# Graph transformer: attention over blocks of 125 nodes, taken two blocks at a time

### What is the reference?

```python
h = jnp.maximum(_layernorm(x, axis=-1), 0.0)
h = h @ Wn + bn
for l in range(4):
    Q = h @ WQ[l] + bQ[l]; K = h @ WK[l] + bK[l]; V = h @ WV[l] + bV[l]
    scores = jnp.sum(Q[dst] * K[src], axis=-1) / sqrt(128)
    seg_max = jax.ops.segment_max(scores, dst, num_segments=3125)
    e = jnp.exp(scores - seg_max[dst])
    attn = e / jax.ops.segment_sum(e, dst, num_segments=3125)[dst]
    messages = jax.ops.segment_sum(attn[:, None] * V[src], dst, num_segments=3125)
    h = _layernorm(h + messages @ WO[l] + bO[l], ln_g[l], ln_b[l])
x = x + h @ Wout + bout
```

### What was edited?

Blocks are taken in pairs, two blocks and their 250 target nodes at a time, in 13 units of two source tiles (the last of one); the odd block 24 stands alone in 7 chunks of up to four tiles. The turned weights of both blocks lie side by side and are now the moving operand, 250 columns of 32-bit numbers; the tile of values is the stationary one. The result is the messages with features on the partitions, which is the form that the product with WO needs, so the turning of the messages is gone. All copies of turned tiles are done by ScalarE. The sum of the weights is no longer a column of the product: ScalarE sums while it takes the exponential, and VectorE adds the 7 partial sums. The division is put off until after the product with WO, where it is one operation for each tile, joined with the addition of h. Scores are made 17 chunks ahead. The row buffers grow from two to four; x gives its memory for one of them, is stored to DRAM ahead of the layers (with bout already added) and loaded again in the last layer's second part.

```diff
+    UNITS, PAIR_CHUNKS, AHEAD = (NT + 1) // 2, 2 * NC, 3
+    LAST_PAIR = NT // 2
...
-        x, h, ident, msg_mem = G["x"], G["h"], G["ident"], G["agg"]
-        msg = msg_mem[0:T, 0:NT * D].rearrange("p (t d) -> p t d", d=D)
+        x, h, ident, agg = G["x"], G["h"], G["ident"], G["agg"]
         cols = sbo("cols3", [128, N])
-        work = sbo("work3", [T, NT, D])
+        q_mem = sbo("q_mem", [128, NT * D])
+        q, work = q_mem[:, 0:N], q_mem[0:T, :].rearrange("p (t d) -> p t d", d=D)
+        spare = agg[0:T, 0:NT * D].rearrange("p (t d) -> p t d", d=D)
+        row = [x[:, :, :].rearrange("p t d -> p (t d)")[:, 0:N], agg[0:T, 0:N], *(sbo(f"arow{k}", [T, N])[:, :] for k in range(2))]
+        wcol = [sbo(f"awcol{k}", [T, 2, 2 * T]) for k in range(T_BANKS)]
+        den = sbo("den3", [T, NT])
...
-        q = sbo("q", [D, N])
         k_high = sbo("k_high", [D, N + 1], FP32R)
         k_low = sbo("k_low", [D, N + 1], FP32R)
-        vals = sbo("vals3", [T, NT, D + 1])
+        vals = sbo("vals3", [T, NT, D])
...
+                    sp.wait_ge(x_made, 1)
+                    load_rows(sp, G["x_dram"], x[:, :, :].rearrange("p t d -> p (t d)"), loaded)
+                    sp.wait_ge(loaded, 128 + LANDED)
...
+                    dve.wait_ge(first_in, 16 * 3)
+                    dve.tensor_tensor(x[:, :, :], x[:, :, :], bout[:, :].unsqueeze(1).broadcast_to([T, NT, D]), ALU.add).then_inc(x_made, 1)
...
+                    single = lambda P: isinstance(P, int) and P == LAST_PAIR
+                    units = lambda P: range(NC if single(P) else UNITS)
+                    tiles = lambda P, u: tiles_of(u) if single(P) else range(2 * u, min(2 * u + 2, NT))
+                    slot = lambda P, e, u: (UNITS * e + u) % T_BANKS
+                    exists = lambda P, half: not isinstance(P, int) or 2 * P + half < NT
+                    chunk_of = lambda t: next(c for c in range(NC) if t in tiles_of(c))
+                    def ahead(P, e, u, act_on):
+                        for k in ((0, 1) if u == 0 else (u + 1,)):
+                            g = k + AHEAD
+                            to, f = (P + 1, 1 - e) if g < PAIR_CHUNKS else (P + 2, e)
+                            half, c = divmod(g % PAIR_CHUNKS, NC)
+                            if exists(to, half):
+                                act_on(to, f, half, c)
+                    def first(act_on, chunks=PAIR_CHUNKS + AHEAD):
+                        for g in range(chunks):
+                            P, (half, c) = g // PAIR_CHUNKS, divmod(g % PAIR_CHUNKS, NC)
+                            act_on(P, P, half, c)
...
                                                      start=(n == 0), stop=(n == len(terms) - 1))
                                 last.then_inc(scores_ready, 1)
...
-                                    last = pe.matmul(sum_ps[p][:, :], wcol[c % T_BANKS][:, j * T:(j + 1) * T], vals[:, t, :],
...
+                            def turn(P, e, u):
+                                ts = tiles(P, u)
+                                halves = 1 if single(P) else 2
+                                pe.wait_ge(exp_done, (2 * P + halves - 1) * NC + (chunk_of(ts[-1]) + 1))
+                                if u >= T_BANKS:
+                                    pe.wait_ge(copied, P * UNITS + (u - T_BANKS + 1 + UNITS))
+                                else:
+                                    before = UNITS + u - T_BANKS if e else max(k for k in range(UNITS) if slot(0, 1, k) == u)
+                                    pe.wait_ge(copied, P * UNITS + (before + 1))
+                                for j, t in enumerate(ts):
+                                    for half in range(halves):
+                                        at = (halves * j + half) * T
+                                        last = pe.transpose(turned_ps[slot(P, e, u)][:, at:at + T], row[2 * e + half][:, t * T:(t + 1) * T], ident[0:T, 0:T])
+                                last.then_inc(turned_ready, 1)
...
+                            def weigh(P, e, u):
+                                if u == 0:
+                                    pe.wait_ge(sum_read, P + 1)
+                                pe.wait_ge(copied, P * UNITS + (u + 1 + UNITS))
+                                wide = T if single(P) else 2 * T
+                                weights = operand(P, e, u)
+                                for j, t in enumerate(tiles(P, u)):
+                                    last = pe.matmul(sum_ps[e][:, 0:wide], vals[:, t, :], weights[:, j, :], start=(t == 0), stop=(t == NT - 1))
+                                if u == units(P)[-1]:
                                     last.then_inc(sum_ready, 1)
...
+                            def step(P, e):
+                                for u in units(P):
+                                    if not single(P):
+                                        ahead(P, e, u, scores)
+                                    turn(P, e, u)
+                                    if u:
+                                        weigh(P, e, u - 1)
+                                weigh(P, e, units(P)[-1])
+                            first(scores)
+                            after_pairs(pe, step)
                         @block.scalar
                         def _(act):
...
+                            act.sem_inc(copied, UNITS)
                             act.preload_act_table(ACT.Exp)
...
+                            def exponential(P, e, half, c):
+                                b, k = 2 * P + half, 2 * e + half
                                 if c == 0:
                                     act.wait_ge(max_done, b + 1)
+                                    act.wait_ge(sum_read, P + 1)
...
                                 a, z = CHUNKS[c]
...
-                                        turned.copy(act, "act", b, c - 1, bank[(c - 1) % T_BANKS], wcol[(c - 1) % T_BANKS])
...
-                                turned.copy(act, "act", b, 5, bank[5 % T_BANKS], wcol[5 % T_BANKS])
...
+                                act.activation(row[k][:, a:z], row[k][:, a:z], ACT.Exp, bias=neg[k][:, :],
+                                               accum_out=expsum[k][:, c:c + 1]).then_inc(exp_done, 1)
+                            def step(P, e):
+                                for u in units(P):
+                                    act.wait_ge(turned_ready, P * UNITS + (u + 1 + 2 * UNITS))
+                                    act.activation(operand(P, e, u), turned(P, e, u), ACT.Copy).then_inc(copied, 1)
+                                    if single(P):
+                                        continue
+                                    for c in ((u + 2,) if u < 3 else (5, 6) if u == 3 else ()):
+                                        exponential(P, e, 1, c)
+                                    if 4 <= u < 4 + NC:
+                                        exponential(P + 1, 1 - e, 0, u - 4)
+                                    if u >= 4 + NC and exists(P + 1, 1):
+                                        exponential(P + 1, 1 - e, 1, u - 4 - NC)
+                            first(exponential, NC + 2)
+                            after_pairs(act, step)
                         @block.vector
                         def _(dve):
...
                             dve.sem_inc(scores_read, NC)
                             dve.sem_inc(sum_read, 2)
...
+                            def maximum(P, e, half, c):
                                 a, z = CHUNKS[c]
+                                b, k = 2 * P + half, 2 * e + half
                                 if c == 0:
...
+                                    dve.wait_ge(bias_in[half], 16 * P + 16)
+                                dve.wait_ge(turned_ready, P * UNITS + ((z // T - 1) // 2 + 1))
                                 dve.wait_ge(scores_ready, b * NC + (c + 1))
...
                                 if c == NC - 1:
                                     dve.wait_ge(scores_read, b * NC + 2 * NC)
...
-                                dve.reciprocal(inv[p][:, :], sum_ps[p][:, D:D + 1]).then_inc(inv_done, 1)
...
-                                dve.tensor_scalar(msg[:, bass.ds(b, 1), :], sum_ps[p][:, 0:D].unsqueeze(1), inv[p][:, :],
...
-                                        turned.copy(dve, "dve", b, c, bank[c % T_BANKS], wcol[c % T_BANKS])
...
+                            def finish(P, e):
+                                for half in range(1 if single(P) else 2):
+                                    b, k = 2 * P + half, 2 * e + half
+                                    dve.wait_ge(exp_done, b * NC + NC)
+                                    dve.tensor_reduce(den[:, bass.ds(b, 1)], expsum[k][:, :], AX.X, ALU.add)
+                                dve.wait_ge(sum_ready, P + 1)
+                                wide = T if single(P) else 2 * T
+                                dve.tensor_copy(cols[:, bass.ds(P * (2 * T), wide)], sum_ps[e][:, 0:wide]).then_inc(sum_read, 1)
```

(108 more changed lines are left out.)

39 lines of the change are left out of this document (10 added, 29 removed).

### What did one profiled run look like?

How to read it: one execution, slowest core, us unless ns; L and a number is a source line. 1 busy time by engine, 2 the same in 40 slices (tenths; PEclk the granted TensorE clock), 3 DMA queues, 4 the chain that set the end, 5 groups by cost and what they waited for, 6 DMA issues and landing times. The chain is left out here.

```text
span 3270.2 us, 63722 instructions
## 1 busy us (share of the span) xinstructions
PE 2689.7 (82%) x21697; PEld 2261.5 (69%) x21697; DVE 2249.2 (69%) x4979; ACT 1676.1 (51%) x2854; POOL 228.0 (7%) x510
## 2 busy tenths in 40 slices
PE   1788888755588888888739999799997999889997
PEld 0555555544466666666628999699986999779997
DVE  8999999635499998999775555455545555545555
ACT  1666666512288887888733444444443444344443
POOL 3000000000000000000001110011101111011110
PEclk9999999877789998899869999999998999999999
DMA  1232322651432335232113332133322333133331
GB/s 40 90 121 107 123 106 106 245 145 61 124 130 102 119 121 169 104 118 100 64 45 122 117 117 101 63 118 117 117 81 86 119 120 119 53 112 119 120 121 40
DMA packets 87027, 351.76 MB, mean 108 GB/s; under 512 B 47396, under 2 KB 59484, under 8 KB 59739
## 3 DMA queue, kind: packets, MB, share of 16 engines
q1 hardware_dynamic: 86841, 349.39, 30.6%
HBM read 284.26 MB, written 64.07 MB: 107 GB/s over the span
## 5 line engine op out<-in xcount | busy, mean ns | idle before, releaser
L1815 DVE CUSTOM_DVE_ANT_0 l_arow<-l_scores,abias 125x500 f32<-125x500 f32 (+1 forms) x525 | 325.3, 621 | 368.3 <-issue 311.5
L1751 PE MATMUL l_asum<-vals,l_awcol 125*125 125x129 f32 x3750 | 516.3, 277 | 34.5 <-DVE l_awcol L1136 34.2
L1751 PEld LDWEIGHTS l_asum<-vals,l_awcol 125*125 125x125 f32 x3750 | 454.6, 187 | 61.7 <-DVE l_awcol L1136 52.8
L1404 PE MATMUL gturned<-ident,grow 125*125 125x125 f32 x2500 | 411.1, 306 | 29.0 <-ACT grow L1342 29.0
L1404 PEld LDWEIGHTS gturned<-ident,grow 125*125 125x125 f32 x2500 | 333.7, 205 | 107.0 <-issue 73.1
L1134 ACT ACTIVATE l_awcol<-l_aturned 125x500 f32<-125x500 f32 (+1 forms) x225 | 122.7, 545 | 516.5 <-PE l_aturned L1760 516.5
L1311 DVE SCALAR_TENSOR_TENSOR grow<-line,a_dst 125x3125 f32<-125x3125 f32 x100 | 347.6, 3476 | 34.9 <-DMA line<-lines_dram 25.3
L1786 ACT ACTIVATE l_arow<-l_arow,l_aneg 125x500 f32<-125x500 f32 (+1 forms) x525 | 323.2, 658 | 81.0 <-DVE l_aneg L1821 81.0
L1320 DVE CUSTOM_DVE_ANT_0 grow<-grow,bias 125x3125 f32<-125x3125 f32 x100 | 341.6, 3416 | 23.9 <-DMA bias<-bias_dram 9.7
L1342 ACT ACTIVATE grow<-grow,neg 125x3125 f32<-125x3125 f32 x100 | 290.4, 2904 | 122.2 <-DVE neg L1323 122.2
L1382 PE MATMUL gparts<-gwcol,h_mem 125*32 125x125 f32 x5000 | 245.6, 292 | 109.3 <-ACT gwcol L1355 109.3
(11 more groups left out here) (320 smaller groups left out, 4549.9 us busy)
## 6 DMA issues: line engine op xcount, KB each, us to landing
abias<-bias_dram SPq DMA_DIRECT2D x100, 1562.5 KB, 6.5
bias<-bias_dram SPq DMA_DIRECT2D x50, 1562.5 KB, 6.5
bias_dram<-lnrow SPq DMA_DIRECT2D x25, 1562.5 KB, 5.2
counts_dram<-pair SPq DMA_DIRECT2D x13, 1562.5 KB, 6.5
pair<-counts_dram SPq DMA_DIRECT2D x13, 1562.5 KB, 16.4
line<-lines_dram SPq DMA_DIRECT2D x8, 1367.2 KB
fixed<-kp SPq DMA_DIRECT2D x250, 4.0 KB, 1.7
agg<-counts_dram SPq DMA_DIRECT2D x2, 1367.2 KB
```

The source lines that it names most:

```text
L1404: last = pe.transpose(bank[q % RING][:, j // 4, j % 4 * T:(j % 4 + 1) * T], row[n % RING][:, t * T:(t + 1) * T], ident[0:T, 0:T])
L1751: last = pe.matmul(sum_ps[p][:, :], wcol[c % T_BANKS][:, j * T:(j + 1) * T], vals[:, t, :], start=(t == 0), stop=(t == NT - 1))
L1815: dve.tensor_tensor_reduce(out=row[p][:, a:z], in0=s_ps[c % S_BANKS][:, 0:z - a], in1=bias[p][0:T, a:z], scale=1.0, scalar=-3.0e38, op0=AL ...
```

### How fast was the old version?

| what | value |
|---|---|
| median time | 3273.34 us |
| profiled execution: time, span | 3271.98 us, 3270.2 us |
| mean granted TensorE clock | 0.929 |
| busy over the span: TensorE, weight loads, VectorE, ScalarE | 82%, 69%, 69%, 51% |
| busy from 2290 to 2610 us (320 us): TensorE, weight loads, VectorE, ScalarE, GpSimd | 291.88, 265.72, 166.81, 129.12, 32.18 us |
| granted clock in that stretch | 0.97 |
| granted clock from 2100 to 2200 us, inside the attention loop | 1.00 |
| `l_asum` matmuls (line 1751), mean of one | 277 ns |
| `l_aturned` transposes (line 1760), mean of one | 271 ns |

### Did it help?

The kernel now needs 3.1% less time.

The changed kernel takes 3170.72 us (median of four runs, 3167.97 to 3173.33) against 3272.99 us for the kernel before in the same session: 0.9685 of its time, interval 0.9668 to 0.9702, or 102.3 us less. That is inside the stated range and on the forecast side, but half as much again as the 66 us that were forecast.

The account below looks back on a forecast made before the run. TensorE was taken to bound the attention loop; 62 us from pairs and 8 from layer ends, less about 1 us per layer for filling, made 66 us less: 3207 us, between 3160 and 3250.

Parts of the forecast that it names:

- The bound: Attention loop: TensorE bounds it, a block taking 13.41 us and a pair 26.8 us before the change.
- The wait taken away: End of each block: TensorE's only wait, 0.39 us for VectorE's last copy, goes; 0.8 us saved per pair.
- Columns: Weighing: two 250-column instructions take 0.42 us per tile where four took 0.44; 0.5 us saved over 25 tiles.
- The layer's end: After the loop: turning of messages (2.9 us) and hand-over (about 1) go, VectorE takes some 2 back; 8 us.
- the filling: Start of each layer: filling the longer look-ahead of scores costs about 1 us per layer.
- shorter pairs, single block: Attention loop: a pair takes 25.5 us, 1.3 less; over 12 pairs and four layers 62 us.
- ScalarE's load: Attention loop: copies, exponentials and sums take under 20.2 us of 25.5 per pair, so ScalarE isn't the bound.
- The way to slower that was named: Half of 13 units wait 0.39 us for ScalarE's copies behind exponentials; pair 28.0 us, about 3325 us; slower 0.07.

### Why the prediction had the direction right and the size too small

The main cause of the gain is that the copies of turned tiles no longer stand behind the maximum in VectorE's queue, so TensorE doesn't wait for them. With all copies moved to ScalarE, each followed by one exponential, and nothing else, the kernel before fell by 80 us (3200.16 us, 0.9754) where the whole change brought 102, and its blocks from 13.54 us on average to 12.73. With the copying engines left alone and only the order of copy and maximum turned round in the first and last chunk of a block, it fell by 66 us. A second part, 0.52 us per pair or some 25 us in the loop, is TensorE's longer instructions, two of 250 columns in place of four of 125.

**The bound: right.** TensorE's stream was named as the bound of the loop. In the changed kernel TensorE is busy for all of the 220 us from 2110 to 2330 us, at a granted clock of 1.00, the upper of its two levels (2.4 GHz).

**The wait taken away: right in kind, half its size.** The step that failed is "the only wait in it is 0.39 us per block for VectorE's last copy": 0.8 us per pair were counted, and the waits cost 1.6 us. The listed idle time begins at the modelled end of the last matmul, 0.277 us after its start, though the next could have started after 0.110 us. And there is a second wait, for the copy of a block's first chunk. The timeline before shows both:

```profile
2348.43 0.67 DVE L1136 COPY l_awcol<-l_aturned 125x500 f32<-125x500 f32 x1
2348.61 0.60 PE L1760 MATMUL l_aturned<-ident,l_arow 125*125 125x125 f32 x4
...
2349.16 1.15 PE L1751 MATMUL l_asum<-vals,l_awcol 125*125 125x129 f32 x8
...
2350.06 0.42 PE L1742 MATMUL l_scores<-k_low,l_q_high 128*125 128x376 f32 x1
...
2358.24 0.83 PE L1751 MATMUL l_asum<-vals,l_awcol 125*125 125x129 f32 x6
2358.25 0.68 DVE L1815 CUSTOM_DVE_ANT_0 l_arow<-l_scores,abias 125x500 f32<-125x500 f32 x1 [0.98 <-issue]
2358.86 0.08 DVE L1815 DVE_READ_ACCUMULATOR2_ANT l_atop<- 125x1 f32 x1
2358.86 0.54 DVE L1136 COPY l_awcol<-l_aturned 125x375 f32<-125x375 f32 x1
2359.45 0.73 PEld L1751 LDWEIGHTS l_asum<-vals,l_awcol 125*125 125x125 f32 x6 [0.58 <-DVE l_awcol L1136]
2359.45 0.93 PE L1751 MATMUL l_asum<-vals,l_awcol 125*125 125x129 f32 x6 [0.38 <-DVE l_awcol L1136]
2360.11 0.19 PEld L1742 LDWEIGHTS l_scores<-k_low,l_q_high 128*125 128x125 f32 x1
2360.14 0.47 PE L1742 MATMUL l_scores<-k_low,l_q_high 128*125 128x500 f32 x1
```

At the end, six instructions from 2358.24 us would have let the next start 0.66 us later, at 2358.90; it started at 2359.45, when the copy behind the maximum was done, a loss of 0.55 us. From that group's start to the next scores this takes 1.90 us, with ScalarE's copies 1.41 us (2349.93 to 2351.34). At the beginning the first copy ends at 2349.10 us and the weighing starts at 2349.16, with no idle time listed at all. From the turning to the next scores it takes 1.45 us there (2348.61 to 2350.06), against 1.24 us with ScalarE's copies (2353.23 to 2354.47). The two differences, 0.49 and 0.21 us, are together what this block shrank by, 0.69 us within rounding. In the next block the maximum ahead of the first copy starts 0.30 us late, for a reason that the trace doesn't show, and the same stretch takes 1.70 us (2362.01 to 2363.71), 0.46 too many. This repeats in every second block, so the pair taken as 26.8 us, twice the short block, really took 27.07. Per pair these waits cost 1.6 us. With 0.5 us for the columns and 0.3 us that came with the pairing, both below, that is the 2.4 us by which a pair got shorter, where 1.3 were forecast.

The Trainium skill ("PSUM — Partial Sum Buffer", section "Engine vs sequencer instructions") states that the queues of ScalarE, VectorE and GpSimd are strictly first in, first out. The trace agrees: the copy that TensorE waited for starts at 2358.86 us, within 0.1 us of the end of the maximum ahead of it, and with the order turned round it starts 0.20 us after the last weighing group does.

**Columns: right.** 0.5 us per pair was forecast for two long instructions in place of four. With the weighing split into halves of 125 columns again, for 23 of 25 tiles, a pair took 25.15 us and not 24.63, 0.52 more.

The Trainium skill ("TensorE: Matmul & The Clock Gate", section "LDWEIGHTS (loading the stationary operand)") gives a weight load a time of its number of columns over 1.2 in nanoseconds, by which 125 columns would be an estimated 104 ns. The traces agree in this: from 32 to 129 moving columns their number makes no difference to the distance. Eight weighing instructions last 1.06 us with 125 columns moving (the changed kernel with halves) and 1.05 us with 129 (the kernel before), and in an earlier stage of the kernel before eight with only 32 moving take as long:

```profile
1625.12 1.06 PE L1393 MATMUL gsum<-gpick,gpart 128*125 128x32 f32 x8 [0.68 <-ACT gpart L1347]
```

The stationary columns were 125, 125 and 128 (with halves), too close together to test the rule of stationary columns itself.

**The layer's end nearly right, the filling too small.** A net 2 us per layer was forecast for the missing turning of messages, less VectorE's smaller operations. In the first three layers it is 27.7 - 25.8 = 1.9 us, and in its parts as well: VectorE's first operation on the product with WO comes 4.2 us sooner behind the weighing, its operations take 2.4 us more. In the last layer, where x is loaded again, it is 0.1 us. About 1 us per layer was forecast for filling the longer look-ahead. From a layer's first scores to its first weighing it now takes 17.0 us (1727.1 to 1744.1) where it took 9.4 (1719.5 to 1728.9). Nine chunks more are scored in it, eight for the look-ahead and one because the first unit of a pair scores two; they are only moved ahead and worth some 5.2 us (0.223 us an instruction of 500 columns, 0.17 of 376). So filling costs some 2.5 us in the first layer, most of it one wait for VectorE's maxima, which was 0.9 us before:

```profile
1741.43 0.50 PE L1730 MATMUL l_scores<-k_low,l_q_high 128*125 128x500 f32 x1 [2.65 <-DVE l_atop L1816]
```

In the next layers it costs 3.4 to 4.0 us; the granted clock in this stretch is 1.00 in the first layer and 0.91 and 0.83 in the two after it.

All terms over the four layers, in us, read from the profiled executions, the scores that are only moved ahead left out:

| term | forecast | measured |
|---|---|---|
| shorter pairs, single block | 62 | 116 |
| ends of layers | 8 | 6 |
| filling the look-ahead | -4 | -13 |
| projections ahead of it | not named | -2 |
| sum | 66 | 107 |

The graph networks ahead took 8 us more in this execution, which leaves 99 us between the two spans. That the time fell inside the range was in part luck: with 117 us from the pairs and only 4 us lost to filling it would be an estimated 3152 us, below the range.

**ScalarE's load: right.** Forecast as not the bound, though it stands in every hand-over. Its copies of 500 columns last 0.59 us and the sums 0.19 us, as assumed, and it is busy 145.48 of the 220 us. The way to slower that was named, waits for ScalarE in half the units, didn't come: its copies wait for nothing but the turning, and TensorE waits for them 1.0 us in three layers. Pairing helps, too, in that the end of the weighing comes once for two blocks. With copies by VectorE the changed kernel took 25.49 us per pair on average, 1.6 less than the kernel before.

What remains between the kernel before with all copies by ScalarE and the changed one is 25.46 - 24.63 = 0.83 us per pair: 0.52 us from the instructions, as the run with halves shows, and 0.3 us that no run took apart. The trace puts it at the ends of the blocks. With ScalarE's copies, the next scores start 0.81 us after a weighing group of eight, so twelve without a stop would take some 1.25 us; they take 1.41, 0.16 us more at each of two ends. In the changed kernel four long instructions take 0.66 us and the six at a pair's end 1.09, which is two more at 0.21 us and no stop.

### What carries over to other kernels?

When an engine bounds a loop, don't take the listed idle time as all that a wait costs: compare the distance between starts with that of undisturbed instructions of the same kind, since a pipelined matmul's modelled end hid some 0.17 us at every stop here, and shorter waits altogether. Take the period over several passes of the loop: here every second block was 0.25 us longer, and one block alone missed it. Look at what stands ahead of a short operation in a queue when the bound engine waits for it; turning two lines round brought 66 us here, where the whole change brought 102. Widening the moving operand pays where the distance between starts no longer falls with the columns: here 0.110 us at 125 and 129 columns, and no less at 32, but 0.21 at 250 and 0.42 at 500. So 250 columns cost 0.21 us in one instruction and 0.22 in two, and by these numbers still wider ones save nothing more.

### What did the runs show of the hardware that was not expected?

Matmuls with 125 and 129 columns of 32-bit numbers moving are equally long apart (1.06 and 1.05 us for eight), so the narrower operand alone would have brought next to nothing. ScalarE's exponential with a running sum costs another instruction of 0.19 us on it, which never reached TensorE, with 13 copies and 14 exponentials in 24.63 us.
